# Joint routing and MoE block of a four-layer kernel: order of the side work and of the copies, pair sums of the experts, places of the late routes

## The chip, the cores and the metric

The kernel runs on one core of a Trainium2 chip. The metric is the device time of one execution in microseconds (us). The engines are PE (TensorE, the matrix engine), DVE (VectorE), ACT (ScalarE), POOL (GpSimd) and SP (SyncE, which here only issues transfers). They run their own instruction streams in order and wait for each other through semaphores.

## The reference

The input is 8 sequences of 256 tokens of width 128, with a context of the same length and width 96. Four layers follow each other, each with a residual: a cross-attention with 16 heads of 64; a mixture of experts (MoE); a second cross-attention with 16 heads of 8; and a gated feed-forward layer with fake-quantised activations and weights. The change is in the block that ends the first layer, computes the second, and prepares the third. Of the MoE, what matters is this:

```python
# per token, z = layernorm(x)
p = softmax(z @ Wg.T)                    # 8 experts
top 2 of p kept, divided by (their sum + 1e-9), the other 6 are 0
h = z @ W1[e].T + b1[e]                  # 512 columns for each expert e
mix = sum over e of p[e] * h[:256] * sigmoid(h[256:])
x = x + mix @ Wo.T + bo * (sum of the kept p)
```

In the third layer the queries come from layernorm(x) of this result, keys and values from layernorm(context).

## The kernel before

The 2048 tokens are 16 tiles of 128 (NT = 16). Weights in fp32 are split into a high and a low half in fp16, so an expert's h takes three matmuls (L864, L865, L866) and the copies come in pairs (`..._hi`, made by ACT, and `..._lo`, made by DVE as the rest). The block that the change touches lies in one `nc.Block`, in which each engine has its program written out by hand, with one function `route_step(i)` and one `tile(k, r)` on every engine. The order inside these functions is the order on the engine; nothing reorders it.

**Routing steps.** `route_step(i)` is called for i = 0 to 16 alone, ahead of the tiles. It is a software pipeline over the token tiles. On PE, step i transposes the attention output o of tile i (L766, eight transposes into two banks), and ACT copies these to `o_t` (L911, two copies, a buffer of two slots). With lag 1 PE multiplies `o_t` of tile i - 1 with the output weights (L785, "project" in what follows; the bank is `y_bank`). DVE adds it to the residual, x1 (L1021), and takes mean and variance (L1024, L1026); POOL makes the reciprocal deviation (L1191, L1193), and DVE with lag 2 writes the normalised z1 (L1031). With lag 3 PE transposes z1 (L793), ACT and DVE copy it (L921, L1036), and with lag 4 PE computes the gate logits (L799 to L801; ACT copies them, L925).

**Side work.** In some of the steps further work stands between these: transposes of W1 (L777, steps 3 to 10, copied by ACT L916 and DVE L1001); small matmuls for biases (steps 5 to 7); transposes of the normalised context, "zc" (L829, steps 8 to 11, ACT's copy L938 a step later); the values V (L841, steps 12 to 15, ACT's copy L943 a step later) and the keys K (L849, steps 13 to 16, L949 and L1084). zc and V share one bank, so each waits for the copy of the one of the step before. POOL fills `k_mask` (L1205) and `q_mix` (L1210) in the later steps; when all is filled and K is done, SP issues twelve transfers into `k_mask` (L1234).

**Routing proper.** `route_tiles(n, stage)` on DVE turns the logits of four tiles into gates in four stages (0: maximum and difference; then exp on ACT, L963; 1: sums and comparisons; 2: ranks, L674 to L686; 3: the gates and the bias term). For n = 0 and 1 all four stages lie in the steps, one a step from `ROUTE_AT` = 8. For n = 2 and 3 only stage 0 does (the last of them in `LATE_PLACES`, a few steps called inside the first tiles), and stages 1 to 3 come inside the MoE tiles, at the places (tile, expert) of `ROUTE_PLACES`.

**MoE tiles.** For each tile r and expert e: PE three matmuls, ACT the sigmoid (L971), DVE the gated product `glu` (L1129), POOL the sum over the experts into `mix` (L1220, seven chained adds of 128x256). `glu` has four slots. One tile later, after expert 3, PE transposes the finished `mix` (L876), ACT copies it (L978), and PE multiplies with Wo (L892). DVE makes x2 (L1153 on) and z2 (L1141), and PE transposes z2 (L897), with a lag of two tiles. The ACT copy of the first z2 (L988, in tile 2 at expert 7) writes where K's halves stood, so ACT waits there for the twelve transfers into `k_mask`:

```python
if isinstance(k, int) and 2 * k + r == LAG_Z2:
    act.wait_ge(k_placed, 192)
```

Of the kernel before, what the change touches and what calls it, by code (L numbers as in the profile page):

```python
# [50 lines left out]
def cross_ffn_network(nc, x, ctx_tok, ctx_t, l0_wq_t, l0_wk_t, l0_wv, l0_wo, l0_bo, f0_wg, f0_w1, f0_b1,  # L51
                      f0_wo_t, f0_bo, l1_qw, l1_qb, l1_kw, l1_kb, l1_vw, l1_vb, l1_g, l1_b, l1_tg, l1_tb,
                      f1_cx, f1_cd, f1_wg, f1_wu, f1_wd, out):
    with ExitStack() as ctx:
# [582 lines left out]
        ROUTE_AT = LAG_GATE + 4  # L637
# [88 lines left out]
        MIXES = E - 1  # L726
# [31 lines left out]
        with nc.Block() as block:  # L758
            @block.tensor
            def _(pe):  # L760
                def route_step(i):
# [142 lines left out]
            def _(act):  # L904
                def route_step(i):
# [7 lines left out]
                    if 0 <= i - W1_AT < W1_UNITS:  # L913
                        n = i - W1_AT
                        act.wait_ge(w1t_done, n + 1)
                        nc.scalar.activation(w1t_hi[:, 512 * n:512 * n + 512], side_bank[0][:, :], ACT.Copy,  # L916
                                             scale=W_SCALE).then_inc(w1t_hi_ready, 1)
                    t = i - LAG_ZT
                    if 0 <= t < NT:
                        act.wait_ge(z1t_done, t + 1)  # L920
                        nc.scalar.activation(zt_hi[:, P * t:P * t + P], z_bank[:, 0:P], ACT.Copy).then_inc(z1_hi_ready, 1)  # L921
                    t = i - LAG_GATE
                    if 0 <= t < NT:
                        act.wait_ge(gates_done, t + 1)
                        nc.scalar.activation(logits[:, t, :], g_bank[:, 0:E], ACT.Copy).then_inc(logits_read, 1)  # L925
                    if i == BIAS_AT + 1:
                        act.wait_ge(bias_done, 1)
                        nc.scalar.activation(q_arr[:, :], side_bank[1][:, 0:D], ACT.Copy).then_inc(bias_read, 1)
                    if i == BIAS_AT + 2:
                        act.wait_ge(bias_done, 2)  # L930
                        nc.scalar.activation(v_arr[C:C + 1, :], side_bank[1][C:C + 1, 0:D], ACT.Copy).then_inc(bias_read, 1)
                    if i == BIAS_AT + 3:
                        act.wait_ge(bias_done, 3)
                        nc.scalar.activation(k_arr[C:C + 1, :], side_bank[1][C:C + 1, 0:D], ACT.Copy).then_inc(bias_read, 1)
# [5 lines left out]
                    if 0 <= i - 1 - V_AT < NT // 4:  # L940
# [4 lines left out]
                                             ACT.Copy).then_inc(v1_read, 1)  # L945
                    if 0 <= i - K_AT < NT // 4:
# [4 lines left out]
                    if i == LAG_PROJECT:  # L951
                        act.wait_ge(wgt_done, 1)
# [783 lines left out]
```

## Time and profile before

| | |
|---|---|
| median of 3 runs | 614.95 us (612.75 to 615.01) |
| profiled execution | 615.03 us |
| its span in the trace | 613.3 us |
| mean granted TensorE clock | 0.906 |
| busy share of the span | PE 84%, DVE 79%, ACT 65%, POOL 54% |

The span is what the trace shows between the first and the last instruction; the execution's time has 1.7 us more around it. Times below are counted from the span's start. The shares are a mean over stages with different limits: the block of the change takes the time from 236 to 438 us.

### The profile page before, as it was taken

What the parts mean: (1) busy time and instruction counts of PE and PEld (TensorE: products, weight loads), DVE (VectorE), ACT (ScalarE), POOL (GpSimd) and SP (SyncE); (2) the same over time, 40 slices, a digit from 0 to 9 for tenths busy, and PEclk for the clock granted to TensorE, in tenths of its full rate; (3) what the DMA queues carried; (4) which work ended last, traced back from release to release, by engine and by line L of the source; (5) the groups of instructions that cost most, each with busy time, mean ns of one, the idle gap of its engine ahead of it and who ended that gap; (6) DMA issues with size and microseconds to landing.
All of it is one profiled execution on the core that took longest, in us unless ns stands there. A gap on an engine that the chain in (4) does not pass through costs nothing. (4 is left out here: it accounts for less than half of the span.)

```text
span 613.3 us, 15675 instructions
## 1 busy us (share of the span) xinstructions
PE 518.2 (84%) x5603; PEld 324.7 (53%) x5604; DVE 482.4 (79%) x1174; ACT 397.0 (65%) x857; POOL 329.4 (54%) x426
## 2 busy tenths in 40 slices
PE   2887999999999987888878689999689999995344
PEld 1343788888888866887743245455323333333103
DVE  2995899999999963758477877777788999966696
ACT  3581999999999983445445345555337888883334
POOL 1621788888888885464445568888533111113002
PEclk9795999999999996999998989999858999997555
DMA  9000000000112110000015200000000000000001
GB/s 223 22 0 1 6 6 7 5 4 15 38 47 73 40 42 2 1 0 2 2 18 61 26 7 18 17 15 14 13 6 12 14 3 2 2 3 0 1 1 68
DMA packets 13696, 12.85 MB, mean 21 GB/s; under 512 B 5099, under 2 KB 11254, under 8 KB 13398
## 3 DMA queue, kind: packets, MB, share of 16 engines
q1 hardware_dynamic: 13622, 11.88, 8.3%
q8 instruction: 45, 0.74, 0.5%
q14 instruction: 29, 0.24, 0.1%
HBM read 7.55 MB, written 1.05 MB: 14 GB/s over the span
## 5 line engine op out<-in xcount | busy, mean ns | idle before, releaser
L473 POOL TENSOR_TENSOR p_lo<-p,p_hi 128x512 f16<-128x512 f32 x128 | 147.8, 1157 | 38.3 <-ACT p L445 32.7
L1383 DVE TENSOR_REDUCE neg_max<-wide 128x2 f32<-128x512 f32 x128 | 84.2, 685 | 5.5 <-PE wide L1287 3.4
L1363 ACT ACTIVATE arena_v<-wide 128x512 f32<-128x512 f32 x128 | 76.3, 599 | 15.7 <-PE wide L1305 12.6
L443 ACT ACTIVATE p_hi<-wide 128x512 f16<-128x512 f32 x128 | 76.4, 597 | 12.0 <-PE wide L392 6.7
L971 ACT ACTIVATE arena_v<-wide 128x256 f32<-128x256 f32 x128 | 48.9, 384 | 52.3 <-PE wide L866 30.2
L487 DVE TENSOR_REDUCE neg_max<-wide 128x4 f16<-128x1024 f32 x64 | 78.4, 1224 | 5.5 <-PE wide L370 1.2
L1220 POOL TENSOR_TENSOR mix<-mix,arena_v 128x256 f32<-128x256 f32 x96 | 70.0, 729 | 22.1 <-DVE arena_v L1129 11.1
L445 ACT ACTIVATE p<-wide 128x512 f32<-128x512 f32 x128 | 77.0, 601 | 0.0
L1129 DVE SCALAR_TENSOR_TENSOR arena_v<-arena_v,gate,wide 128x256 f32<-128x256 f32 x128 | 58.5, 478 | 21.8 <-ACT arena_v L971 18.2
L411 PE MATMUL wide<-arena_v,p_hi 128*128 128x65 f16 x512 | 54.7, 195 | 4.3 <-POOL p_lo L473 4.2
L1287 PE MATMUL wide<-arena_o,arena_v 64*128 64x256 f16 x256 | 54.4, 299 | 2.5 <-PEq L758 1.3
L864 PE MATMUL wide<-arena_v,zt_halves 128*128 128x512 f16 x128 | 49.9, 390 | 6.6 <-DVE arena_v L1129 5.7
L415 PE MATMUL wide<-arena_v,p_lo 128*128 128x65 f16 x512 | 54.5, 194 | 0.0
L413 PE MATMUL wide<-arena_v,p_hi 128*128 128x64 f16 x512 | 54.4, 193 | 0.0
L499 DVE TENSOR_TENSOR qk_lo<-wide,qk_hi 128x512 f16<-128x512 f32 x64 | 44.1, 689 | 10.6 <-ACT qk_hi L451 8.8
L1305 PE MATMUL wide<-arena_v,arena_o 64*128 64x256 f16 x256 | 51.5, 285 | 0.1
L1443 POOL TENSOR_TENSOR xres<-xres,y_norm 128x64 f32<-128x64 f32 x32 | 10.2, 319 | 75.3 <-DVE y_norm L1394 75.3
L411 PEld LDWEIGHTS wide<-arena_v,p_hi 128*128 128x128 f16 x512 | 46.6, 97 | 7.2 <-POOL p_lo L473 3.9
L865 PE MATMUL wide<-arena_v,zt_halves 128*128 128x512 f16 x128 | 49.9, 390 | 0.0
L866 PE MATMUL wide<-arena_v,zt_halves 128*128 128x512 f16 x128 | 49.8, 389 | 0.0
L413 PEld LDWEIGHTS wide<-arena_v,p_hi 128*128 128x128 f16 x512 | 47.2, 98 | 0.7
L415 PEld LDWEIGHTS wide<-arena_v,p_lo 128*128 128x128 f16 x512 | 47.1, 97 | 0.0
(271 smaller groups left out, 1343.8 us busy)
## 6 DMA issues: line engine op xcount, KB each, us to landing
shift_rows<-neg_max_t SPq DMA_DIRECT2D x128, 0.5 KB
arena_v<-in_f_w SPq DMA_DIRECT2D x8, 256.0 KB, 2.9
arena_o<-ctx_halves SPq DMA_DIRECT2D x12, 128.0 KB
arena_v<-arena_o SPq DMA_DIRECT2D x96, 16.0 KB
xres<-in_x SPq DMA_DIRECT2D x1, 1024.0 KB, 8.9
out<-xres SPq DMA_DIRECT2D x4, 256.0 KB, 2.2
arena_o<-in_ctx_t SPq DMA_DIRECT2D x1, 768.0 KB, 6.2
arena_v<-in_ctx_tok SPq DMA_DIRECT2D x4, 192.0 KB, 2.6
```

Of the source, the lines that this page charges most:

```text
L411: nc.tensor.matmul(dst, p_hi[:, ring, at:at + P], v_hi[:, tile, h, :], start=(k == 0), stop=False)
L413: nc.tensor.matmul(dst[:, 0:DH0], p_hi[:, ring, at:at + P], v_lo[:, tile, h, :], start=False, stop=False)
L415: last = nc.tensor.matmul(dst, p_lo[:, ring, at:at + P], v_hi[:, tile, h, :], start=False, stop=(k == QT - 1))
L443: nc.scalar.activation(p_hi[:, s % RING, cols], score_bank[s % 2][:, cols], ACT.Exp, scale=SCALE0)
L445: nc.scalar.activation(p32[:, s % 2, cols], score_bank[s % 2][:, cols], ACT.Exp, scale=SCALE0).then_inc(p32_ready, 1)
L473: nc.gpsimd.tensor_tensor(p_lo[:, s % RING, cols], p32[:, s % 2, cols], p_hi[:, s % RING, cols], ALU.subtract).then_inc(lo_ready, 1)
L487: nc.vector.tensor_reduce(neg_max[:, g, 0:8].rearrange("p (r j q) -> p r j q", r=2, j=2)[:, :, pp, :], max_bank[:, :].rearrange("p (r q k) ...
L1129: nc.vector.scalar_tensor_tensor(glu[:, e % 4, :], sig[:, e % 2, :], gate[:, bass.ds(k * 2 + r, 1), e:e + 1].rearrange("p a b -> p (a b)") ...
L1220: nc.gpsimd.tensor_tensor(mix[:, r % 2, :], glu[:, 0, :] if e == 1 else mix[:, r % 2, :], glu[:, e % 4, :], ALU.add).then_inc(mixed, 1)
L1287: last = nc.tensor.matmul(max_bank[s % 2][:, S * q:S * q + S], q_mix[rows, g, at + P * q:at + P * q + P], k_mask[rows, s % 2, g, at:at + S ...
L1363: nc.scalar.activation(p1[:, s % RING1, :], score_bank[s % 2][:, :], ACT.Exp, scale=SCALE1).then_inc(p1_ready, 1)
L1383: nc.vector.tensor_reduce(neg_max1[:, g, QT * j:QT * j + QT], max_bank[s % 2][:, :].rearrange("p (q k) -> p q k", q=QT), AX.X, ALU.max, ne ...
```

## The change

1. On PE, project moves from behind the W1 transposes to the end of the step; on DVE, the x1 chain and z1 move to the end of the side work of the step too, ahead of the routing stage.
2. On ACT, the copies of a step come in another order: o_t, exp, zc, V, biases, W1, z1, logits, K. Before, it was o_t, W1, z1, logits, biases, zc, V, K, exp.
3. `ROUTE_AT` is 7 for 8: DVE's stage 0 comes a step earlier; exp has its place in the same step as before, the one after stage 0.
4. `glu` has eight slots, in another buffer. POOL adds experts in pairs: 0 and 1 to 2 and 3 as one instruction of 128x512, then 4 and 5 as another, then the two halves into `mix`, then experts 6 and 7 one by one: five instructions for seven. The reciprocal deviation stands ahead of these.
5. The six late routing stages lie at tiles 1, 3, 5, 7, 9 and 11 instead of two each in tiles 1, 2 and 3.

The diff, cut (the moved ACT copies and the moved DVE chain are word for word the old lines; of ACT only exp is shown):

```diff
-        ROUTE_AT = LAG_GATE + 4
+        ROUTE_AT = LAG_GATE + 3
...
-        glu = temp_v(4 * HF).rearrange("p (r n) -> p r n", r=4)
+        glu = arena_o[:, GT * N + N:GT * N + N + E * HF].rearrange("p (r n) -> p r n", r=E)
         mix = sb1("mix", [P, 2, HF])
+        mix_two = arena_o[:, GT * N + 2 * N:GT * N + 2 * N + 2 * HF].rearrange("p (r n) -> p r n", r=2)
...
-        MIXES = E - 1
+        MIXES, MIXED_BY = 5, (1, 1, 1, 1, 2, 2, 4, 5)
...
-                    t = i - LAG_PROJECT
-                    if 0 <= t < NT:
-                        pe.wait_ge(o_t_read, 2 * t + 2)
-                        wait(pe, x1_ready, t - 1)
-                        for c in range(H0 // 2):
-                            last = nc.tensor.matmul(y_bank[t % 2][:, 0:D], o_t[:, t % 2, c, :], wo[:, c, :],
-                                                    start=(c == 0), stop=(c == H0 // 2 - 1))
-                        last.then_inc(y1_done, 1)
                     t = i - LAG_ZT
                     if 0 <= t < NT:
                         pe.wait_ge(z1_ready, t + 1)
...
                         wait(pe, k_lo_ready, n)
                         nc.tensor.matmul(side_bank[0][:, :], k_arr[:, :], zc_t[:, 512 * n:512 * n + 512], start=True,
                                          stop=True).then_inc(k_done, 1)
+                    t = i - LAG_PROJECT
+                    if 0 <= t < NT:
+                        pe.wait_ge(o_t_read, 2 * t + 2)
+                        wait(pe, x1_ready, t - 1)
+                        for c in range(H0 // 2):
+                            last = nc.tensor.matmul(y_bank[t % 2][:, 0:D], o_t[:, t % 2, c, :], wo[:, c, :],
+                                                    start=(c == 0), stop=(c == H0 // 2 - 1))
+                        last.then_inc(y1_done, 1)
...
+                    n = (i - ROUTE_AT) // 4
+                    if i == ROUTE_AT + 4 * n + 1 and 0 <= n < GATES:
+                        four = slice(4 * n, 4 * n + 4)
+                        act.wait_ge(logits_shifted, n + 1)
+                        nc.scalar.activation(prob[:, four, :], logits[:, four, :], ACT.Exp,
+                                             scale=1.0 / W_SCALE).then_inc(prob_ready, 1)
...
-
+                    t = i - LAG_PROJECT
+                    if 0 <= t < NT:
+                        dve.wait_ge(y1_done, t + 1)
+                        nc.vector.tensor_tensor(xres[:, t, :], y_bank[t % 2][:, 0:D], xres[:, t, :],
+                                                ALU.add).then_inc(x1_ready, 1)
+                        dve.wait_ge(x1_ready, t + 1)
+                        nc.vector.bn_stats(stats[:, t, :], xres[:, t, :]).then_inc(st1, 1)
+                        dve.wait_ge(st1, t + 1)
+                        nc.vector.bn_aggr(mv[:, t, :], stats[:, t, :]).then_inc(mv1, 1)
+                    t = i - LAG_Z
+                    if 0 <= t < NT:
+                        dve.wait_ge(rs1, t + 1)
+                        wait(dve, z1t_done, t - 1)
+                        nc.vector.tensor_scalar(z1[:, t % 2, 0:D - 1], xres[:, t, 0:D - 1], mv[:, t, 0:1],
+                                                rstd[:, t:t + 1], ALU.subtract, ALU.mult).then_inc(z1_ready, 1)
                     n = (i - ROUTE_AT) // 4
                     stage = (i - ROUTE_AT) % 4
                     if 0 <= n < GATES - 2 or GATES - 2 <= n < GATES and stage == 0:
                         route_tiles(dve, n, stage)
 
...
-                ROUTE_PLACES = [(1, 1), (1, 5), (2, 1), (2, 4), (3, 1), (3, 4)]
+                ROUTE_PLACES = [(1, 4), (3, 4), (5, 4), (7, 4), (9, 4), (11, 2)]
...
-                            if e >= 4:
-                                dve.wait_ge(mixed, k * (2 * MIXES) + (r * MIXES + max(e - 4, 1)))
-                            elif has(k, r - 1):
-                                dve.wait_ge(mixed, k * (2 * MIXES) + ((r - 1) * MIXES + e + 4))
-                            nc.vector.scalar_tensor_tensor(glu[:, e % 4, :], sig[:, e % 2, :],
+                            if (r, e) == (0, 0):
+                                dve.wait_ge(o_t_done, NT)
+                            if has(k, r - 1):
+                                dve.wait_ge(mixed, (r - 1) * MIXES + MIXED_BY[e])
+                            nc.vector.scalar_tensor_tensor(glu[:, e, :], sig[:, e % 2, :],
                                                            gate[:, bass.ds(k * 2 + r, 1), e:e + 1].rearrange("p a b -> p (a b)"),
                                                            h_bank[e % 4][:, 0:HF], ALU.mult,
                                                            ALU.mult).then_inc(glu_ready, 1)
...
                         nc.gpsimd.memset(q_mix[:, n, :].bitcast(F32), 0.0).then_inc(slots_filled, 1)
 
                 def tile(k, r):
-                    for e in range(1, E):
-                        if has(k, r):
-                            pool.wait_ge(glu_ready, k * (2 * E) + (r * E + e + 1))
-                            if e == 1:
-                                wait(pool, mix_t_done, k * 2 + (r - 1))
-                            else:
-                                pool.wait_ge(mixed, k * (2 * MIXES) + (r * MIXES + e - 1))
-                            nc.gpsimd.tensor_tensor(mix[:, r % 2, :], glu[:, 0, :] if e == 1 else mix[:, r % 2, :],
-                                                    glu[:, e % 4, :], ALU.add).then_inc(mixed, 1)
-                        if has(k, r - LAG_Z2) and e == AT_RSTD:
-                            p = slice(r % 2, r % 2 + 1)
-                            pool.wait_ge(var2_ready, k * 2 + (r - LAG_Z2 + 1))
-                            nc.gpsimd.tensor_tensor(rstd_x2[:, p], var_x2[:, p], minus_half[:, 0:1], ALU.pow).then_inc(rs2, 1)
+                    if has(k, r - LAG_Z2):
+                        p = slice(r % 2, r % 2 + 1)
+                        pool.wait_ge(var2_ready, k * 2 + (r - LAG_Z2 + 1))
+                        nc.gpsimd.tensor_tensor(rstd_x2[:, p], var_x2[:, p], minus_half[:, 0:1], ALU.pow).then_inc(rs2, 1)
+                    if has(k, r):
+                        first, done = E * r, MIXES * r
+                        pool.wait_ge(glu_ready, first + 4)
+                        nc.gpsimd.tensor_tensor(mix_two[:, :, :], glu[:, 0:2, :], glu[:, 2:4, :], ALU.add).then_inc(mixed, 1)
+                        pool.wait_ge(mixed, done + 1)
+                        pool.wait_ge(glu_ready, first + 6)
+                        nc.gpsimd.tensor_tensor(mix_two[:, :, :], mix_two[:, :, :], glu[:, 4:6, :], ALU.add).then_inc(mixed, 1)
+                        pool.wait_ge(mixed, done + 2)
+                        wait(pool, mix_t_done, r - 1)
+                        nc.gpsimd.tensor_tensor(mix[:, r % 2, :], mix_two[:, 0, :], mix_two[:, 1, :], ALU.add).then_inc(mixed, 1)
+                        for e in (6, 7):
+                            pool.wait_ge(mixed, done + e - 3)
+                            pool.wait_ge(glu_ready, first + e + 1)
+                            nc.gpsimd.tensor_tensor(mix[:, r % 2, :], mix[:, r % 2, :], glu[:, e, :],
+                                                    ALU.add).then_inc(mixed, 1)
                 tiles_of(pool, tile)
```

On PE, a step in which V and K stand (step 14; the numbers are those of each program's own lines). Before:

```order
L766 MATMUL wide<-ident,arena_o 128x128 x8
L785 MATMUL wide<-wo,o_t 128x128 x8
L793 MATMUL wide<-ident,z 128x128
L799 MATMUL wide<-wgt_hi,zt_halves 128x8
L800 MATMUL wide<-wgt_hi,zt_halves 128x8
L801 MATMUL wide<-wgt_lo,zt_halves 128x8
L841 MATMUL wide<-v_arr,arena_v 128x128 x4
L849 MATMUL wide<-arena_v,k_arr 128x512
```

The same step on PE in the changed kernel:

```order
L767 MATMUL wide<-ident,arena_o 128x128 x8
L786 MATMUL wide<-ident,z 128x128
L792 MATMUL wide<-wgt_hi,zt_halves 128x8
L793 MATMUL wide<-wgt_hi,zt_halves 128x8
L794 MATMUL wide<-wgt_lo,zt_halves 128x8
L834 MATMUL wide<-v_arr,arena_v 128x128 x4
L842 MATMUL wide<-arena_v,k_arr 128x512
L849 MATMUL wide<-wo,o_t 128x128 x8
```

Project (the rows with `wo,o_t`) is now the last of the step, and V follows the gates directly. On ACT, the same step before:

```order
L911 ACTIVATE o_t<-wide 128x512 x2
L921 ACTIVATE zt_halves<-wide 128x128
L925 ACTIVATE arena_v<-wide 128x8
L943 ACTIVATE v<-wide 128x512
L949 ACTIVATE ctx_halves<-wide 128x512
```

And in the changed kernel:

```order
L912 ACTIVATE o_t<-wide 128x512 x2
L928 ACTIVATE v<-wide 128x512
L951 ACTIVATE zt_halves<-wide 128x128
L955 ACTIVATE arena_v<-wide 128x8
L959 ACTIVATE ctx_halves<-wide 128x512
```

The copy of V of the step before (`v<-wide`) now comes directly behind the o_t copies, ahead of z1 and the logits. On DVE, step 3 before (`arena_v<-wide` is W1's low half, `xres` x1, `z` z1, then the one-time work for context and biases):

```order
L1001 SCALAR_TENSOR_TENSOR arena_v<-wide,arena_v 128x512
L1021 TENSOR_TENSOR xres<-wide,xres 128x128
L1024 BN_STATS stats<-xres 128x6
L1026 BN_AGGR mv<-stats 128x2
L1031 TENSOR_SCALAR z<-xres,mv,rstd 128x127
L1036 TENSOR_TENSOR zt_halves<-wide,zt_halves 128x128
L1042 COPY arena_v<-b_cols 128x4
L1055 BN_STATS cstats<-arena_v 128x6 x4
L1059 BN_AGGR cmv<-cstats 128x2 x4
L1065 TENSOR_SCALAR k_arr<-k_rows,tg_col 96x128
```

And in the changed kernel:

```order
L1002 SCALAR_TENSOR_TENSOR arena_v<-wide,arena_v 128x512
L1022 TENSOR_TENSOR zt_halves<-wide,zt_halves 128x128
L1028 COPY arena_v<-b_cols 128x4
L1041 BN_STATS cstats<-arena_v 128x6 x4
L1045 BN_AGGR cmv<-cstats 128x2 x4
L1051 TENSOR_SCALAR k_arr<-k_rows,tg_col 96x128
L1053 TENSOR_TENSOR q_gain<-ident 128x128
L1056 TENSOR_SCALAR q_gain<-q_gain,g_col 128x128
L1058 COPY q_gain<-b_col 128x1
L1059 MEMSET last_one 1x127
L1060 TENSOR_SCALAR v_arr<-vw_ext,tg_col 96x128
L1075 TENSOR_TENSOR xres<-wide,xres 128x128
```

x1 moved behind the one-time work. On POOL, one steady tile before, with the beginning of the next (`rstd_x` is the reciprocal deviation of an earlier tile's x2):

```order
L1220 TENSOR_TENSOR mix<-arena_v 128x256
L1220 TENSOR_TENSOR mix<-mix,arena_v 128x256
L1225 TENSOR_TENSOR rstd_x<-var_x,minus_half 128x1
L1220 TENSOR_TENSOR mix<-mix,arena_v 128x256 x5
L1220 TENSOR_TENSOR mix<-arena_v 128x256
```

And a steady tile in the changed kernel:

```order
L1215 TENSOR_TENSOR rstd_x<-var_x,minus_half 128x1
L1219 TENSOR_TENSOR arena_o<-arena_o 128x512
L1222 TENSOR_TENSOR arena_o<-arena_o 128x512
L1225 TENSOR_TENSOR mix<-arena_o 128x256
L1229 TENSOR_TENSOR mix<-mix,arena_o 128x256 x2
```

Seven adds of 256 columns became two of 512 and three of 256.

## Rows read from the trace of the kernel before

**Rows 1.** Windows: length, busy of PE, PEld, DVE, ACT, POOL; clock, DMA share, GB/s

```profile
236.20:313.60 77.40, 66.00 (x535) 60.91 (x536) 48.55 (x199) 34.12 (x87) 37.26 (x58) 0.94 0.01 1
345.50:438.20 92.70, 82.52 (x407) 42.86 (x405) 70.73 (x190) 47.94 (x137) 72.30 (x106) 0.98 0.05 14
```

**Rows 2.** Timeline of step 10: start, us, engine, line [idle before and releaser]

```profile
279.28 1.04 PE L766 MATMUL wide<-ident,arena_o 128*128 128x128 f32 x8
...
280.35 1.08 ACT L911 ACTIVATE o_t<-wide 128x512 f32<-128x512 f32 x2 [1.67 <-PE wide L766]
...
280.59 1.95 PE L785 MATMUL wide<-wo,o_t 128*128 128x128 f32 x16
...
281.32 0.60 ACT L916 ACTIVATE arena_v<-wide 128x512 f16<-128x512 f32 x1
...
282.38 0.27 PE L793 MATMUL wide<-ident,z 128*128 128x128 f32 x1
...
283.65 0.61 PE L829 MATMUL wide<-ident,arena_v 128*96 128x128 f32 x4 [0.95 <-ACT arena_v L938]
```

**Rows 3.** Timeline of step 14 and the start of step 15, PE and ACT

```profile
299.11 1.04 PE L766 MATMUL wide<-ident,arena_o 128*128 128x128 f32 x8
...
302.31 0.61 ACT L943 ACTIVATE v<-wide 128x512 f32<-128x512 f32 x1
...
303.06 1.13 PE L841 MATMUL wide<-v_arr,arena_v 97*128 97x128 f32 x8 [0.96 <-ACT v L943]
...
304.89 1.04 PE L766 MATMUL wide<-ident,arena_o 128*128 128x128 f32 x8
```

**Rows 4.** Timeline: the start of step 3, and DVE's one-time work

```profile
248.08 1.04 PE L766 MATMUL wide<-ident,arena_o 128*128 128x128 f32 x8
...
253.15 0.16 DVE L1042 COPY arena_v<-b_cols 128x4 f32<-128x4 f32 x1
...
255.61 0.15 DVE L1074 TENSOR_SCALAR v_arr<-vw_ext,tg_col 96x128 f32<-96x128 f32 x1
```

**Rows 5.** Groups by line, POOL's adds: busy, mean ns of one, idle before

```profile
L1220 POOL TENSOR_TENSOR mix<-mix,arena_v 128x256 f32<-128x256 f32 x96 | 70.0, 729 | 22.1 <-DVE arena_v L1129 11.1 <-POOL mix L1220 0.4
...
L1443 POOL TENSOR_TENSOR xres<-xres,y_norm 128x64 f32<-128x64 f32 x32 | 10.2, 319 | 75.3 <-DVE y_norm L1394 75.3
...
L1530 POOL TENSOR_TENSOR xres<-xres,arena_v 128x512 f32<-128x512 f32 x3 | 4.2, 1419 | 10.3 <-DVE arena_v L1640 10.3
```

**Rows 6.** Timeline: first expert, x1 of tile 15, the transfers, ACT's wait for them

```profile
313.58 0.38 PE L864 MATMUL wide<-arena_v,zt_halves 128*128 128x512 f16 x1
...
314.07 0.29 DVE L1021 TENSOR_TENSOR xres<-wide,xres 128x128 f32<-128x128 f32 x1
...
317.78 8.53 SPq L1234 DMA_DIRECT2D arena_o<-ctx_halves  x12
...
345.54 0.28 ACT L988 ACTIVATE ctx_halves<-wide 128x128 f32<-128x128 f32 x1 [2.27 <-DMA arena_o<-ctx_halves]
```

**Rows 7.** Timeline of a steady tile, and the last transposes of mix

```profile
372.21 0.44 PE L876 MATMUL wide<-ident,mix 128*128 128x128 f32 x2 [0.47 <-POOL mix L1220]
...
374.40 0.48 DVE L1129 SCALAR_TENSOR_TENSOR arena_v<-arena_v,gate,wide 128x256 f32<-128x256 f32 x1 [0.17 <-ACT arena_v L971]
...
438.20 0.44 PE L876 MATMUL wide<-ident,mix 128*128 128x128 f32 x2 [3.05 <-POOL mix L1220]
```

**Rows 8.** Timeline of DVE: first row of a late stage 2, next gated product

```profile
346.91 0.42 DVE L674 TENSOR_TENSOR arena_v<-arena_v 128x256 f32<-128x256 f32 x1
...
349.47 1.46 DVE L1129 SCALAR_TENSOR_TENSOR arena_v<-arena_v,gate,wide 128x256 f32<-128x256 f32 x3
```

**Rows 9.** Windows of PE alone: busy us (instructions), granted clock, DMA share

```profile
328.00:330.00 2.00, 0.36 (x2) 1.00 0.53 61
332.00:334.00 2.00, 2.00 (x6) 0.50 0.56 66
348.00:350.00 2.00, 0.13 (x2) 1.00 0.00 0
```

More of the change, by code:

```diff
@@ L912, in route_step @@
                                                  bank[:, :].rearrange("p (c q) -> p c q", c=4), ACT.Copy).then_inc(o_t_read, 1)
[L913 to L934, printed above, removed]
+                    n = (i - ROUTE_AT) // 4
[4 more added lines that the diff above has]
+                                             scale=1.0 / W_SCALE).then_inc(prob_ready, 1)
                     if 0 <= i - 1 - ZC_AT < NT // 4:
@@ L945, in route_step @@
                                              ACT.Copy).then_inc(v1_read, 1)
+                    if i == BIAS_AT + 1:
+                        act.wait_ge(bias_done, 1)
+                        nc.scalar.activation(q_arr[:, :], side_bank[1][:, 0:D], ACT.Copy).then_inc(bias_read, 1)
+                    if i == BIAS_AT + 2:
+                        act.wait_ge(bias_done, 2)
+                        nc.scalar.activation(v_arr[C:C + 1, :], side_bank[1][C:C + 1, 0:D], ACT.Copy).then_inc(bias_read, 1)
+                    if i == BIAS_AT + 3:
+                        act.wait_ge(bias_done, 3)
+                        nc.scalar.activation(k_arr[C:C + 1, :], side_bank[1][C:C + 1, 0:D], ACT.Copy).then_inc(bias_read, 1)
+                    if 0 <= i - W1_AT < W1_UNITS:
+                        n = i - W1_AT
+                        act.wait_ge(w1t_done, n + 1)
+                        nc.scalar.activation(w1t_hi[:, 512 * n:512 * n + 512], side_bank[0][:, :], ACT.Copy,
+                                             scale=W_SCALE).then_inc(w1t_hi_ready, 1)
+                    if i == LAG_PROJECT:
+                        act.wait_ge(wgt_done, 1)
+                        nc.scalar.activation(wgt_hi[:, :], z_bank[:, 0:E], ACT.Copy, scale=W_SCALE).then_inc(wgt_hi_ready, 1)
+                    t = i - LAG_ZT
+                    if 0 <= t < NT:
+                        act.wait_ge(z1t_done, t + 1)
+                        nc.scalar.activation(zt_hi[:, P * t:P * t + P], z_bank[:, 0:P], ACT.Copy).then_inc(z1_hi_ready, 1)
+                    t = i - LAG_GATE
+                    if 0 <= t < NT:
+                        act.wait_ge(gates_done, t + 1)
+                        nc.scalar.activation(logits[:, t, :], g_bank[:, 0:E], ACT.Copy).then_inc(logits_read, 1)
                     if 0 <= i - K_AT < NT // 4:
@@ L950, in route_step @@
                                              ACT.Copy).then_inc(k_hi_ready, 1)
-                    if i == LAG_PROJECT:
-                        act.wait_ge(wgt_done, 1)
-                        nc.scalar.activation(wgt_hi[:, :], z_bank[:, 0:E], ACT.Copy, scale=W_SCALE).then_inc(wgt_hi_ready, 1)
                     if i == 1:
@@ L958, in route_step @@
                                                  ACT.Copy).then_inc(rows_filled, 1)
-                    n = (i - ROUTE_AT) // 4
-                    if i == ROUTE_AT + 4 * n and 0 <= n < GATES:
-                        four = slice(4 * n, 4 * n + 4)
-                        act.wait_ge(logits_shifted, n + 1)
-                        nc.scalar.activation(prob[:, four, :], logits[:, four, :], ACT.Exp,
-                                             scale=1.0 / W_SCALE).then_inc(prob_ready, 1)
                 def tile(k, r):
@@ L1017, in route_step @@
                                                        ALU.subtract).then_inc(wgt_lo_ready, 1)
-                    t = i - LAG_PROJECT
-                    if 0 <= t < NT:
-                        dve.wait_ge(y1_done, t + 1)
-                        nc.vector.tensor_tensor(xres[:, t, :], y_bank[t % 2][:, 0:D], xres[:, t, :],
-                                                ALU.add).then_inc(x1_ready, 1)
-                        dve.wait_ge(x1_ready, t + 1)
-                        nc.vector.bn_stats(stats[:, t, :], xres[:, t, :]).then_inc(st1, 1)
-                        dve.wait_ge(st1, t + 1)
-                        nc.vector.bn_aggr(mv[:, t, :], stats[:, t, :]).then_inc(mv1, 1)
-                    t = i - LAG_Z
-                    if 0 <= t < NT:
-                        dve.wait_ge(rs1, t + 1)
-                        wait(dve, z1t_done, t - 1)
-                        nc.vector.tensor_scalar(z1[:, t % 2, 0:D - 1], xres[:, t, 0:D - 1], mv[:, t, 0:1],
-                                                rstd[:, t:t + 1], ALU.subtract, ALU.mult).then_inc(z1_ready, 1)
                     t = i - LAG_ZT
```

2 lines of the change are left out of this document (added).

## The prediction

> **What bounds the kernel now.** I read the busy time by stage first [rows 1]. In the routing stage, 236.2 to 313.6 us, no engine is full: PE 66.0 of 77.4 us, DVE 48.6, POOL 37.3, ACT 34.1. So it is bound by who waits for whom inside a step. In the MoE tiles after 345.5 us PE (82.5 of 92.7), POOL (72.3) and DVE (70.7) are all close to the period, which is a loop through the three.
>
> The timeline of one routing step shows what PE does while ACT copies. In step 10 [rows 2] the transposes of o start at T0 = 279.28 and ACT starts the two copies into o_t at T0 + 1.07. PE then issues the W1 transposes and the 16 project matmuls at T0 + 1.31, because o_t of the *previous* step is what they read; they last until T0 + 3.1 and cover the copies. Only at the end does PE wait, 0.95 us, for the ACT copy of zc. In steps 13 to 15 it is the same with the copy of v, 0.96 us, and the period is 304.89 - 299.11 = 5.78 us [rows 3]. Step 3 starts at 248.08 [rows 4] and the first expert at 313.58 [rows 6], so steps 3 to 16 take 65.5 us.
>
> In the tiles one stretch is ruled by a transfer: ACT stands 2.27 us for the twelve k_mask transfers [rows 6], which are issued from 317.78 and whose last is down at about 345.5. After that the tiles run to the last mix at 438.20 [rows 7]; the rest, to the end of the span, is not touched.
>
> **The routing steps, part by part.** *Project goes to the end of the step.* The matmuls are the same, so PE's work is the same; what changes is what stands ahead of the wait. Now the side matmuls (zc, V, K) come directly after z and the gates, and the first of them needs the ACT copy of the previous step's bank. ACT's new order puts that copy right behind this step's o_t copies, which cannot start before the transposes of o are done. By [rows 2] the o_t copies start at T0 + 1.07 and the copy behind them 0.97 later (281.32 - 280.35); by [rows 3] it takes 0.61, and 0.14 pass until PE starts (303.06 - 302.31 - 0.61). So side work starts at T0 + 2.79. V and K issue in 304.89 - 303.06 = 1.83 [rows 3], and project in 282.38 - 280.59 = 1.79 [rows 2]. Period: 2.79 + 1.83 + 1.79 = 6.41, against 3.95 (303.06 - 299.11) + 1.83 = 5.78 before. The three steps with V and K, 13 to 15, cost +0.62 each, +1.86.
>
> The other steps are laid out from the same blocks (estimates of mine; + is longer): steps 6 and 7 +0.3 together; 8 to 10 +0.8, where the zc copy sets the start in the same way; 11 and 12 +2.1, where zc or V waits and DVE also has the zc normalisation and a routing stage ahead of its x1 chain; step 16 +1.3, because z of tile 13 now waits for z1, which stands behind the x1 of the project at the end of step 15 (an estimate of some 1.3 us for that chain).
>
> *The x1 chain on DVE goes behind the side work.* In steps 3 and 4 that is the one-time work from the bias column copy at 253.15 to v_arr at 255.61 + 0.15 [rows 4], 2.6 us in one step. x1 comes later by it, then POOL's variance and power, then z1, then PE's transpose of z: +0.5 in step 3, +1.6 in step 4, and -0.9 in step 5, where that work was waited for before. Sum over the 14 steps: 1.86 + 0.3 + 0.8 + 2.1 + 1.3 + 0.5 + 1.6 - 0.9 = **+7.5**, so 73.0 for the 65.5. Bounds: if all but the steps with V and K come out even, +1.9; if each of steps 9 to 16 loses the 0.96 of rows 3 once more, +15. I stay with the step by step sum.
>
> *Routing a step earlier* (stage 0 one step sooner, exp in the same step as before): stage 0 and exp of the third four tiles no longer stand between the last K and the first gated product, so the first tile runs shorter. I cost this at nothing, since the tiles then stand at the transfers below; were these not in the way, it would be worth up to 4 us.
>
> **The transfers.** They wait for the last slots_filled, which POOL signals after the variance and power of tile 15: x1 of tile 15 starts at 314.07 and the first transfer at 317.78 [rows 6], 3.71 us later. Now step 16 ends at 248.08 + 73.0 = 321.1, project is its last work on PE, nothing of DVE stands ahead of x1, and I give it 0.3 for project to drain: 321.4. Nothing in the change shortens the 27.76 us from the first issue to ACT's release (345.54 - 317.78). ACT is released at 352.9, **+7.3**. Before, ACT came there 2.27 us early, since the late routes ahead of it filled the time; now only the one at (1,4) of them does, and the first tile is shorter too, so it comes there some 9 us early and stands.
>
> **After the release.** Before: 438.20 - 345.54 = 92.66. *The pair sums.* Seven chained adds become two of 512 columns and three of 256. No row shows a 128x512 add among these tiles, so its price is bounded by [rows 5]: 0.73 us, if an instruction costs the same at any width, and 1.42, the mean of the 128x512 adds near the end. Between 64 columns at 0.319 and 256 at 0.729 the slope is 2.1 ns a column, which gives 0.729 + 256 x 0.0021 = 1.27; I take 1.27. It matters where it stands: the second pair add needs the gated product of expert 5, which before was needed only by the fifth add. The loop goes from one finished mix, M, to the next: PE transposes mix (372.21 in [rows 7], M about 0.05 earlier), then computes experts 4 and 5, and the product of expert 5 ends at 374.40 + 0.48 = M + 2.72. Then 0.08 until POOL starts, the pair add at 1.27, and three adds of 0.73 with 0.14 ahead of each: 2.72 + 0.08 + 1.27 + 3 x 0.87 = **6.68 a tile**. Before, ten tiles took 438.20 - 372.21 = 65.99, 6.60 each. POOL has less work (2 x 1.27 + 3 x 0.73 = 4.73 for 7 x 0.73 = 5.11), and the period does not fall, since the loop has one more expert in it ahead of the long add. At 0.73 for the pair add the loop would be 6.14, which is under PE's own need (82.5 us busy [rows 1] over some 13.3 tiles, 6.2 a tile).
>
> *Late routes spread out.* The stages at tiles 5, 7, 9 and 11 come after the release, where before all but the last two came ahead of it. A stage 2 of before ran from 346.91 to 349.47, 2.56 us of DVE [rows 8]. It now stands between the products of experts 4 and 5, so in the loop. DVE is idle for 22 us of the stretch [rows 1], some 1.6 a tile, of which I take half to lie where a stage can use it: 1.8 a stage, 7.3 for four (between 0, if all of it hides, and 10.2). Stretch: 9.6 from the release to the mix of tile 3 (1.1 for the rest of tile 2, a tile of 6.68, the stage at (3,4)), 12 x 6.68 = 80.2, and 7.3: 97.1, **+4.4**. With the pair add at its bounds it is -1.4 (12 x 0.48 less, since PE's 6.2 then rules) to +6.2 (12 x 0.15 more).
>
> **Sum.** +7.3 and +4.4 make +11.7 to the profiled execution's 615.03 (0.1 over the median of the runs shown, 614.95): **626.7, say 627**.
>
> **The rivals.** *(a) The clock falls more often.* After a hole in which PE was busy 0.36 of 2.00 us the granted clock was 0.50 from 332 to 334 [rows 9], the lower of its two levels (1.2 and 2.4 GHz). Another hole, 0.13 of 2.00 at 348, left it at 1.00, so it is not certain. The change makes one hole of some 9 us and one of about 2 us in each stage tile; a fall at half clock lengthens the transposes and expert products that lie in the loop, about 1 us each time as I estimate it: five falls +5, 632. [...]
>
> *(b) The pair add is cheap*, near 0.73 as the 256-column add is. Then the tiles go at PE's 6.2: 12 x -0.48 = -5.8, 621.
>
> *(c) Faster.* If the zc and v copies were done before PE comes to the side work, PE would not wait, and a step with V and K would take 1.09 for the transposes, z and gates, and 1.83 + 1.79: 4.71, which is -1.07 in four such steps, -0.95 in the four with zc [rows 2], -0.6 in two more: -9.3. With +4.4 behind it: 610. For it speaks that project no longer holds the side work up; against it, that the copy stands behind the o_t copies on ACT, and these behind the transposes. It decides at T0 + 2.16: side work that starts earlier than that makes a step shorter than its 5.78.
>
> *(d) The two halves cancel*: steps +2, the loop at PE's pace and spread stages in DVE's slack -2: 615, nothing measurable.
>
> **How the numbers follow.** A run can tell about 0.5% (3.1 us). Chances: forecast 0.60, of 623.5 to 631; (a) 0.10; (b) 0.10; (c) 0.11; (d) 0.09. Range: (d) and (c) lie below, of which I keep out nearly all of (c) and some of (d); (a) and (b) lie inside with their bounds, so 613 to 634. The likeliest case alone has 623 to 631. Faster by over 0.5% is (c), 0.11; within 0.5% (d) and a little of (b), 0.10; slower the rest, 0.79.
>
> **What the profile would show.** Steps: a wait of PE for the v copy of some 0.6 to 1.6 us in steps 13 to 15, with the period 6.4 and the first expert at about 321. Transfers: first issue near 325 and ACT's wait for them some 9 us. Tiles: period 6.7 in tiles without a stage, 1.8 more in those with one; the 128x512 add at 1.27. If the steps are at 5 us or below, (c) was right; if the wait for the transfers is short or gone, the transfers went faster or started otherwise than I reckon; if the clock is at 0.5 in more than one stretch, (a).

## The result, and the profile after

The changed kernel takes 622.47 us (median of 4 runs, 622.12 to 624.48), the kernel before 613.85 (4 runs, 612.17 to 615.01): a ratio of 1.0149, interval 1.0112 to 1.0187, so slower, by some 9 us. The profiled execution of the changed kernel took 624.48 us, with a span of 622.8 and a clock of 0.910.

By stage, the columns as in [rows 1]: the routing stage from its first transposes to the first expert, and the stretch from the release to the last mix.

```profile
234.41:320.36 85.95, 69.84 (x535) 62.51 (x536) 51.60 (x204) 34.34 (x90) 38.17 (x58) 0.92 0.00 1
352.00:448.20 96.20, 82.86 (x402) 42.43 (x402) 72.17 (x210) 48.42 (x137) 67.32 (x78) 0.97 0.05 13
```

Both stretches are longer. In the tiles PE has the same work (82.9 us for 82.5) and POOL less (67.3 for 72.3), so there the loss is waiting. In the steps PE is busy 69.8 us for 66.0 with the same number of matmuls, at a mean clock of 0.92 for 0.94, so part of that loss is the clock (below). The timeline of step 14 answers to [rows 3]:

```profile
303.23 1.04 PE L767 MATMUL wide<-ident,arena_o 128*128 128x128 f32 x8
...
304.31 1.08 ACT L912 ACTIVATE o_t<-wide 128x512 f32<-128x512 f32 x2 [2.92 <-PE wide L767]
...
305.28 0.60 ACT L928 ACTIVATE v<-wide 128x512 f32<-128x512 f32 x1
...
306.03 1.13 PE L834 MATMUL wide<-v_arr,arena_v 97*128 97x128 f32 x8 [1.07 <-ACT v L928]
...
307.85 1.95 PE L849 MATMUL wide<-wo,o_t 128*128 128x128 f32 x16
309.64 1.04 PE L767 MATMUL wide<-ident,arena_o 128*128 128x128 f32 x8
```

V waits 1.07 us for its copy, which stands behind the o_t copies, and project, which used to run meanwhile, comes after. The step takes 309.64 - 303.23 = 6.41 us for 5.78. The timeline around the transfers, with the start of step 3 ahead and the last mix behind, answers to [rows 4, 6, 7]:

```profile
244.81 1.04 PE L767 MATMUL wide<-ident,arena_o 128*128 128x128 f32 x8
...
320.36 0.38 PE L865 MATMUL wide<-arena_v,zt_halves 128*128 128x512 f16 x1
...
320.56 0.29 DVE L1075 TENSOR_TENSOR xres<-wide,xres 128x128 f32<-128x128 f32 x1 [0.47 <-PE wide L849]
...
324.28 8.54 SPq L1239 DMA_DIRECT2D arena_o<-ctx_halves  x12
...
352.01 0.28 ACT L989 ACTIVATE ctx_halves<-wide 128x128 f32<-128x128 f32 x1 [9.61 <-DMA arena_o<-ctx_halves]
...
448.16 0.44 PE L877 MATMUL wide<-ident,mix 128*128 128x128 f32 x2 [2.96 <-POOL mix L1229]
```

From step 3 to the first expert it is 75.55 us (before 65.50), from there over x1 of tile 15 to the release 31.65 (before 31.96), and from the release to the last mix 96.15 (before 92.66). Together 203.35 for 190.12, which is 13.2 us more. The medians differ by only 8.6: the profiled execution of before began step 3 late (248.08, against 243.6 to 246.1 in all others below), and it is at the slow end of its runs. Against the changed kernel's trace, 1.8 us of this lie ahead of the block (its first transposes start at 236.25 for 234.41) and 1.4 in steps 0 to 2, where both programs have the same order on PE (11.83 us at a mean clock of 0.60 for 10.40 at 0.68). All sums below therefore count from the start of step 3.

The tiles and their price, from the timeline (mix transposes of tiles 3, 4 and 5) and the groups by line:

```profile
362.05 0.44 PE L877 MATMUL wide<-ident,mix 128*128 128x128 f32 x2 [0.64 <-POOL mix L1229]
...
368.61 0.44 PE L877 MATMUL wide<-ident,mix 128*128 128x128 f32 x2
...
377.39 0.44 PE L877 MATMUL wide<-ident,mix 128*128 128x128 f32 x2 [0.67 <-POOL mix L1229]
```

```profile
L1222 POOL TENSOR_TENSOR arena_o<-arena_o 128x512 f32<-128x512 f32 x16 | 20.3, 1270 | 20.6 <-DVE arena_o L1128 20.5
L1219 POOL TENSOR_TENSOR arena_o<-arena_o 128x512 f32<-128x512 f32 x16 | 20.3, 1267 | 17.1 <-DVE arena_o L1128 17.1
```

A tile without a stage takes 6.56 us, one with a stage 8.78 here. The add of 512 columns costs 1.27 us, and among its adds POOL waits longest for the product of expert 5 (20.5 us in all, ahead of the second pair add).

### The profile page after: what moved, and what is told of

The parts are those of the page before. It is cut to its first block and busy times, and to the rows that moved or that the text cites. A ratio compares the mean times of both kernels' runs of the same rounds, so it can differ in the third digit from the quotient of the medians.

```text
span 622.8 us, 15592 instructions
## 1 busy us (share of the span) xinstructions
PE 521.5 (84%) x5603; PEld 327.3 (53%) x5604; DVE 476.5 (77%) x1174; ACT 396.0 (64%) x857; POOL 324.7 (52%) x394
## 5 line engine op out<-in xcount | busy, mean ns | idle before, releaser
L1128 DVE SCALAR_TENSOR_TENSOR arena_o<-arena_v,gate,wide 128x256 f32<-128x256 f32 x128 | 59.0, 479 | 32.8 <-ACT arena_v L972 30.1
L865 PE MATMUL wide<-arena_v,zt_halves 128*128 128x512 f16 x128 | 49.3, 385 | 8.1 <-DVE arena_o L1128 8.1
L867 PE MATMUL wide<-arena_v,zt_halves 128*128 128x512 f16 x128 | 49.3, 385 | 0.0
L866 PE MATMUL wide<-arena_v,zt_halves 128*128 128x512 f16 x128 | 49.3, 385 | 0.0
L451 ACT ACTIVATE qk_hi<-wide 128x512 f16<-128x512 f32 x64 | 38.3, 599 | 12.6 <-PE wide L360 12.6
```

Of the source, the lines that this page charges most:

```text
L1128: nc.vector.scalar_tensor_tensor(glu[:, e, :], sig[:, e % 2, :], gate[:, bass.ds(k * 2 + r, 1), e:e + 1].rearrange("p a b -> p (a b)"), h_ ...
```

## The experiments

Each was timed in five rounds against the kernel before; the medians of before in these sessions were 610.8 to 612.3 us. Against those the changed kernel's 622.47 would be 1.017 to 1.019; ratios of different sessions are compared with that in mind, and the sums by stage with more trust.

**The parts one by one, on the kernel before.** First the routing steps of the changed kernel alone (PE's, DVE's and ACT's `route_step`, and `ROUTE_AT`).

The edit is the hunks of the change's diff that lie in these functions, of which the first lines are:

```diff
-        ROUTE_AT = LAG_GATE + 4
+        ROUTE_AT = LAG_GATE + 3
...
-                    t = i - LAG_PROJECT
-                    if 0 <= t < NT:
-                        pe.wait_ge(o_t_read, 2 * t + 2)
...
```

> The kernel before with the routing steps of the changed kernel (order on PE, DVE and ACT, ROUTE_AT 7) and nothing else of the change. Theory (side work waits for copies that stand behind the o_t copies; the transfers start 3.7 us after x1 of tile 15): first expert 7 to 8 us later counted from the start of the block, ACT's wait for the transfers about 5 us instead of 2.3, stretch after the release as before (92.7), in all +6 to +7, 620 to 621. Rival (the cost of the change lies in the tiles, in the spread stages and pair sums; the steps only shift waits): 614 to 615.

Measured 620.06 us, ratio 1.0134 (1.0103 to 1.0164). Step 3 to the first expert takes 75.79 us, 10.3 more than before, of which part is the clock (below). ACT waits 5.44 us at the release:

```profile
350.90 0.28 ACT L988 ACTIVATE ctx_halves<-wide 128x128 f32<-128x128 f32 x1 [5.44 <-DMA arena_o<-ctx_halves]
```

The time is 8.6 us over the 611.42 of its own session, more than the +6 to +7 of the forecast, in which the clock was not reckoned. The stretch behind the release is 90.96, 1.7 less than before where none was forecast, since more of tile 2 is done when ACT is let go (the mix of tile 2 is transposed 2.8 us ahead of the release, before 0.3 us behind it).

Then the places of the late stages alone.

```diff
-                ROUTE_PLACES = [(1, 1), (1, 5), (2, 1), (2, 4), (3, 1), (3, 4)]
+                ROUTE_PLACES = [(1, 4), (3, 4), (5, 4), (7, 4), (9, 4), (11, 2)]
```

> The kernel before with the six late routing stages at tiles 1, 3, 5, 7, 9 and 11 and nothing else. Theory: the transfers land when they did, ACT waits some 9 us for them instead of 2.3, and three more stages stand behind the release at 1.4 to 2 us each: +4 to +6, 618 to 620. Rival (a stage costs the same wherever it stands, or hides in the slack of DVE): 613.5 to 615.

Measured 615.05 us, ratio 1.0062 (1.004 to 1.0084), just under the forecast in size. The steps are those of before (65.51 us), and the trace shows both sides of the trade: a longer wait, then a longer stretch, 441.01 - 343.60 = 97.41 us for 92.66.

```profile
343.60 0.28 ACT L988 ACTIVATE ctx_halves<-wide 128x128 f32<-128x128 f32 x1 [7.58 <-DMA arena_o<-ctx_halves]
```

```profile
441.01 0.69 PE L876 MATMUL wide<-ident,mix 128*128 128x128 f32 x2 [3.05 <-POOL mix L1220]
```

Then the eight slots and the pair sums alone (POOL's `tile`, `glu`, `MIXES` and the waits on it, as in the diff of the change).

> The kernel before with the eight slots and the pair sums and nothing else. Theory: the 512-column add takes 1.27 us and the loop from mix to mix is as long as before (6.55 to 6.65 a tile): 613 to 615. Rival (the pair sums save POOL time that shows, hidden in the changed kernel by the stages): 6.2 a tile, 608 to 610.

Measured 611.43 us, ratio 1.0002 (0.998 to 1.0024): nothing, as forecast. In the trace the tiles from the mix of tile 3 to the last take 78.60 us for 79.14, so 0.5 us less. Reorder and spread alone add up to 1.0196, which is the loss of the whole change.

**Which wait it is.** In the changed kernel, ACT's copies of the step before were put ahead of the o_t copies.

The blocks for zc, V and the biases move as they are; of V the diff is:

```diff
                 def route_step(i):
...
+                    if 0 <= i - 1 - V_AT < NT // 4:
+                        n = i - 1 - V_AT
+                        act.wait_ge(v1_done, n + 1)
...
                     t = i
                     if t < NT:
                         act.wait_ge(o_t_done, t + 1)
...
-                    if 0 <= i - 1 - V_AT < NT // 4:
-                        n = i - 1 - V_AT
-                        act.wait_ge(v1_done, n + 1)
...
```

> The changed kernel with ACT's copies of the step before (context, V, biases) ahead of the o_t copies of the step. Theory: PE does not wait for them any more; steps 13 to 15 fall from 6.4 to about 5.2 and steps 8 to 12 by 0.5 to 1.0 each, the clock holds, the first expert comes 7 to 10 us sooner and the transfers with it: 613 to 616. Rival (the steps are held by DVE, whose x1 chain stands at the end): less than 2 us, 621 to 623.

Measured 615.14 us, ratio 1.0068 (1.0043 to 1.0093). In step 14 the copy of V is made before the step begins, and V waits for nothing (PE, then ACT):

```profile
297.03 1.04 PE L767 MATMUL wide<-ident,arena_o 128*128 128x128 f32 x8
...
298.62 1.14 PE L834 MATMUL wide<-v_arr,arena_v 97*128 97x128 f32 x8
...
302.24 0.93 PE L767 MATMUL wide<-ident,arena_o 128*128 128x128 f32 x7
```

```profile
295.94 0.59 ACT L915 ACTIVATE v<-wide 128x512 f32<-128x512 f32 x1
...
298.11 1.08 ACT L932 ACTIVATE o_t<-wide 128x512 f32<-128x512 f32 x2 [1.57 <-PE wide L767]
```

The step falls from 6.41 to 5.21 us, as forecast, and step 3 to the first expert to 65.74. But steps 8 to 11 stay at 4.83 to 5.03, as in the changed kernel: there the DVE rival was right. PE waits there for the z1 of DVE, in step 9:

```profile
274.77 0.33 PE L786 MATMUL wide<-ident,z 128*128 128x128 f32 x1 [0.92 <-DVE z L1085]
```

With nothing waited for on the side banks, the changed order is no better than the one before.

The other way round: project on PE was put back behind the W1 transposes, all else left as changed.

```diff
                         last.then_inc(w1t_done, 1)
+                    t = i - LAG_PROJECT
+                    if 0 <= t < NT:
+                        pe.wait_ge(o_t_read, 2 * t + 2)
...
                                          stop=True).then_inc(k_done, 1)
-                    t = i - LAG_PROJECT
-                    if 0 <= t < NT:
-                        pe.wait_ge(o_t_read, 2 * t + 2)
...
```

> The changed kernel with project on PE back behind the W1 transposes (the x1 chain on DVE and the order on ACT stay). Theory (project covers the o_t copies and the copies behind them): the wait for the v copy goes, steps 13 to 15 take 4.8 to 5.2 instead of 6.4, step 3 to the first expert some 63 to 66 us instead of 75.6, in all -8 to -11, 612 to 615. Rival (the DVE order holds the steps): not under 620.

Measured 611.58 us, ratio 1.0018 (0.9999 to 1.0037). Step 14:

```profile
294.25 1.04 PE L767 MATMUL wide<-ident,arena_o 128*128 128x128 f32 x8
...
297.10 1.14 PE L842 MATMUL wide<-v_arr,arena_v 97*128 97x128 f32 x8
...
298.93 0.82 PE L767 MATMUL wide<-ident,arena_o 128*128 128x128 f32 x6
```

4.68 us, no wait, and 61.46 us from step 3 to the first expert, 4.0 under before: the order of ACT and DVE, with `ROUTE_AT` at 7, is a gain when project covers the copies. Moving project to the end turned it into a loss: 75.55 - 61.46 = 14.1 us in the changed kernel's trace, of which 3.3 are the clock (below), and 10.8 with the clock up (72.24 with late stages back). The time as a whole is no better than before, since what stands behind the release is as in the changed kernel (a stretch of 96.10 us).

**Transfers and stages.** In the changed kernel the late stages were put back to tiles 1 to 3 (the line of the second experiment, reversed), and in another the fills were made a step earlier.

> The changed kernel with the late routing stages back at tiles 1, 2 and 3. Theory (stages ahead of the release lie in ACT's wait for the transfers, behind it they are paid): the release stays, ACT's wait falls from 9.6 to about 5.5, the stretch behind the release falls from 96 to about 90, in all -4 to -6, 617 to 618. Rival (the spread costs nothing in the changed kernel, all of its loss is in the steps): 621 to 623.

> The changed kernel with POOL's fills of k_mask and q_mix one step earlier (FILL_AT 7), so that the transfers wait for the last low half of K and no longer for the fill behind tile 15's variance. Theory: first transfer some 4 us sooner (about 320.2 in the clock of the changed kernel's trace), down 27.7 later as before, ACT's wait 5 to 6, in all -4, 618 to 619. Rival (the transfers go at their own end: earlier ones take longer, or something else holds ACT): 621 to 623.

```diff
-        W1_AT, BIAS_AT, ZC_AT, V_AT, K_AT, FILL_AT = 3, 5, 8, 12, 13, 8
+        W1_AT, BIAS_AT, ZC_AT, V_AT, K_AT, FILL_AT = 3, 5, 8, 12, 13, 7
```

Measured 618.57 us (ratio 1.0131, 1.0105 to 1.0157) and 619.77 (1.0131, 1.0101 to 1.0161). Each is 0.6 to 0.8 us above its forecast. By the times alone both are only a little under the changed kernel, and their intervals overlap with its own; the traces tell them apart. With the stages back, the wait is 6.41 us and the stretch behind it 440.50 - 349.11 = 91.39, 4.8 less:

```profile
349.11 0.28 ACT L989 ACTIVATE ctx_halves<-wide 128x128 f32<-128x128 f32 x1 [6.41 <-DMA arena_o<-ctx_halves]
```

With the early fills, the transfers start right behind K's low half, ahead of x1 of tile 15 instead of 3.7 us after it, and ACT waits 5.83 us:

```profile
318.57 0.69 DVE L1070 TENSOR_TENSOR ctx_halves<-wide,ctx_halves 128x512 f16<-128x512 f32 x1 [0.51 <-ACT ctx_halves L959]
319.35 2.18 SPq L1239 DMA_DIRECT2D arena_o<-ctx_halves  x3
...
319.73 0.29 DVE L1075 TENSOR_TENSOR xres<-wide,xres 128x128 f32<-128x128 f32 x1 [0.47 <-PE wide L849]
```

**All mended.** Copies first, late stages back and early fills together:

> The changed kernel with three amendments: copies of the step before ahead of the o_t copies, late stages back at tiles 1 to 3, fills one step earlier. Theory: the three are about additive, release some 4 us sooner than before's and the stretch behind it 90 to 91: 605 to 607. Rival (ACT's wait vanishes and another bound takes over at once): 609 to 611.

Measured 607.62 us, ratio 0.9944 (0.9924 to 0.9964), slower than forecast: in step 10 the early fill stood ahead of the W1 shift on POOL, PE waited, and the clock fell behind it (7.60 us for 5.01). Then with project back, in place of the copies' order:

> The changed kernel with project on PE back behind the W1 transposes, the late stages back at tiles 1 to 3, and the fills one step earlier. Theory (the three costs are separate: 14 us of steps, 4 us between x1 of tile 15 and the transfers, 5 us of stages behind the release): step 3 to the first expert 61.5, first transfer at about the first expert, release to last mix 91: 600 to 604. Rival (with the transfers out of the way the first tiles themselves hold ACT back, and the gains overlap): 606 to 608, like the one with three amendments before.

> The same, and ACT's copies of the step before ahead of the o_t copies. Theory: with project as cover no copy is waited for, so the order of the copies matters nothing: same as without it within 1 us. Rival (copies by age help by themselves): 2 us or more faster, steps 6 and 7 under 3.7.

> The first of these three with the seven chained adds and four slots of before in place of the pair sums. Theory (pair sums are worth nothing, 6.55 against 6.60 a tile): within 1.5 us of it, slower rather than faster. Rival (with the late stages and transfers out of the way POOL's smaller sum shows): 4 us or more slower.

Measured 603.79 us (ratio 0.9866, 0.9827 to 0.9905), 604.31 (0.987, 0.9835 to 0.9904) and 606.49 (0.9912, 0.9879 to 0.9944). The first (e9_best below) is faster than both kernels, by 8 us and some 19. From step 3 to its first expert it takes 62.51 us (61.5 forecast; 1.0 is in step 10). Its first expert, release and last mix (PE, ACT, PE):

```profile
307.62 0.38 PE L865 MATMUL wide<-arena_v,zt_halves 128*128 128x512 f16 x1
```

```profile
337.08 0.28 ACT L989 ACTIVATE ctx_halves<-wide 128x128 f32<-128x128 f32 x1 [3.61 <-DMA arena_o<-ctx_halves]
```

```profile
427.52 0.44 PE L877 MATMUL wide<-ident,mix 128*128 128x128 f32 x2 [2.96 <-POOL mix L1229]
```

The order of the copies adds nothing once project is the cover. Whether the pair sums are worth something there stays open. Without them the median is 2.7 us higher, more than the 1.5 of the forecast, but the intervals overlap. By the trace the stretch behind the release is 90.44 us with them and 92.71 without; of this difference only 0.6 lies in the twelve tiles behind the mix of tile 3 (78.63 for 79.22), and 1.7 ahead of it, where the clock was 1.00 with them and 0.88 without. The last experiment moved the fills ahead of the variance on POOL instead of a step earlier.

```diff
+                    n = t - FILL_AT
+                    if 0 <= n < 2 * GT:
...
                     pool.wait_ge(mv1, t + 1)
...
-                    n = t - FILL_AT
-                    if 0 <= n < 2 * GT:
...
```

> As e9_best, with the fills at their old steps (FILL_AT 8) but ahead of the variance on POOL inside the step, where POOL waits for DVE anyway. Theory: the transfers still start when K's last low half is done, and the wait of PE for the W1 shift in step 10 (2.05 us in e9_best, period 6.0) goes back to a period of 5.0: 1 us sooner, 602 to 603.5. Rival (a fill ahead of the variance delays x1's chain, z comes later): 604 to 606.

Measured 604.32 us, ratio 0.9888 (0.9864 to 0.9912): no better, and the reason given for it failed. Step 10 takes 5.82 us and not 5.0, as the fill now runs beside DVE's bias column copy, which takes 0.97 us for its usual 0.16 ([rows 4]):

```profile
274.77 1.03 POOL L1194 COPY arena_o<-slot_fill 128x1024 f32<-128x1024 f32 x1
274.85 0.97 DVE L1028 COPY arena_v<-b_cols 128x4 f32<-128x4 f32 x1 [0.77 <-POOL arena_v L1186]
```

## Why the prediction was right, step by step

- *The steps.* The period of 6.41 us in steps with V and K was met to the hundredth, in the changed kernel's step 14 and with late stages back (6.41 and 6.40), and V starts 2.80 us into step 14 (306.03 - 303.23) where 2.79 was forecast. With late stages back the clock held through the steps, and step 3 to the first expert took 72.24 us where 73.0 was forecast. Single estimates were off by up to 0.7 us both ways: steps 11 and 12 +1.4 for +2.1, step 4 +1.1 for +1.6, steps 6 and 7 +0.5 for +0.3. That the wait for a copy behind the o_t copies is the cause of most of it is shown from both ends, by the copies first and by project back. For steps 8 to 11 the reason given, the zc copy, is not the only one: with that copy out of the way PE waits as long for z1 from DVE.
- *The clock in the steps* was not in the sum. In the changed kernel's profile PE was at half clock twice, in steps 12 and 13, which took 6.81 and 8.48 us, where the same order with the clock up took 5.58 and 6.41 (late stages back): 3.3 us. Rival (a) had looked for this in the tiles. There it fell once, at the hole of the release (below), and not in the stage tiles: from 362 to the last mix the clock was 1.00, while before fell twice (330 to 336 and 354 to 360 us). By the sign that the prediction gives for (a), half clock in more than one stretch, a part of (a) came, but in the steps.
- *The transfers.* 324.28 - 320.56 = 3.72 us from x1 of tile 15 to the first transfer (3.71 forecast), 27.73 to the release (27.76), a wait of 9.61 (some 9). In all fourteen kernels the first issue to the release took 27.6 to 28.1 us. The early fills show that the fill behind the variance was what held them.
- *The tiles.* The pair add 1.27 us, as taken; 6.55 to 6.56 a tile for 6.68 forecast; the stages at tiles 5, 7, 9 and 11 added 2.2, 1.2, 2.3 and 1.8 us, 7.5 for the 7.3 forecast. Release to last mix 96.15 for 97.1.
- *Routing a step earlier* was not tested alone. With the steps of the changed kernel the way from the first expert to the first mix fell from 12.27 to 9.16 us (9.84 with the reorder alone, 12.26 with the spread alone), and it was costed at nothing, as it went into the wait for the transfers.
- *The sum* was +11.7. From step 3 to the last mix the traces give +13.2, of which 3.3 is the clock in the steps; the medians give +8.6 in the first session. The median, 622.47, is 1 us under the 623.5 to 631 of the likeliest case and inside the range of 613 to 634. The forecast is on the high side of the times in part because its base, the profiled execution of before at 615.03, is 1.2 us over the median of before and was late ahead of the change; and without the 3.3 us of the clock the stretches add up to +9.9, so the trace comes near the sum with the help of a fall that was not in it. That the first expert came at 320.36 where 321 was forecast is luck: step 3 began 3.3 us earlier than in the trace of before, and the clock took 3.3 us back.
- *The rivals.* The pair add was not cheap (b). The wait did not go away (c), though 4.0 of the 9.3 us that (c) priced came when project was put back: its step of 4.71 was then met by 4.68, with project as the cover and not by copies that were done in time. Nothing cancelled (d): the steps and the stages both lost.

## What to carry to other kernels

A long piece of work that needs nothing from its own step is the cover for the copies made in that step; moving it to the end exposes every copy that queues behind them. Putting the exposed copies first brought the steps back to 65.74 us, the cover brought them to 61.46. A fixed transfer that ends in a wait makes work ahead of its release free and work behind it dear: ask of each movable piece on which side it stands, and look first at what starts the transfer. A sum of instructions saved on an engine is worth little when the loop through it gets one more link in return (here 0.5 us over twelve tiles).

## What the runs showed of the hardware that was not expected

The clock fell in some executions of the same order of steps and not in others. Of the four kernels with the routing steps of the change, each profiled once, it fell in steps 12 and 13 in the changed kernel, in 12 to 14 with the reorder alone, in 14 with the early fills, and in none with the late stages back. By the windows of PE (as in [rows 9]), in the changed kernel:

```profile
290.00:292.00 2.00, 1.25 (x11) 1.00 0.05 8
292.00:294.00 2.00, 2.00 (x13) 0.55 0.00 0
...
300.00:302.00 2.00, 2.00 (x8) 0.50 0.00 0
```

And with the late stages back, where the steps are the same:

```profile
290.00:292.00 2.00, 0.92 (x11) 1.00 0.00 0
292.00:294.00 2.00, 2.00 (x21) 1.00 0.04 8
```

The waits ahead of these rows are the same, about 1.1 us for a copy. The Trainium skill ("TensorE: Matmul & The Clock Gate", section "HAM oscillation — how this bites in real kernels") describes a kernel in which the wait behind each burst of matmuls is longer than the burst, and the engine is throttled again every time. The steps here are another case, with waits much shorter than the work between them; the clock fell in one execution and not in the other, so what decides it stays open. The hole at the release is nearer to that kernel: PE stood there 7.64 us, and the trace agrees, since from 353 to 356 us the clock was 0.50.

```profile
353.14 0.61 PE L865 MATMUL wide<-arena_v,zt_halves 128*128 128x512 f16 x1 [7.64 <-DVE arena_o L1128]
```

```profile
353.00:356.00 3.00, 2.86 (x7) 0.50 0.00 0
```

The other surprise is the DVE copy of 128x4 in the last experiment: it starts at 274.85 beside POOL's fill and takes 0.97 us for 0.16, so that it ends at 275.82, just behind the fill (274.77 + 1.03 = 275.80). The Trainium skill ("SBUF — State Buffer", section "SBUF: two separate sides") says that some DVE operations and any GpSimd operation exclude each other from one port pair for a whole instruction; the trace agrees, to 0.02 us. Not every DVE operation is held: in e9_best one that starts beside such a fill takes its usual 0.28 us.

```profile
274.48 1.03 POOL L1204 COPY arena_o<-slot_fill 128x1024 f32<-128x1024 f32 x1
274.50 0.28 DVE L1022 TENSOR_TENSOR zt_halves<-wide,zt_halves 128x128 f16<-128x128 f32 x1
```

A fill moved into POOL's idle time is not free if such a copy of DVE is on the path then.
